# First cross attention of a decoder: row scatters a pair later, and the last pair's norm ahead of the ranks of the two pairs left

## The diff under test

The scatters of `Cross0` run one pair later: in the loop's round b POOL scatters pair b-3, where it scattered pair b-2, and two pairs are left for `Experts(0)` where one was; there the last pair's power is now ahead of all of them (it was behind the first transfer). The last pair's statistics are taken inside the loop, right after its addition to x and ahead of `dve_rank_b` of pair 5. The rank of pair 6 moves from the end of `Cross0` into the experts' route, and the norm of pair 7 is applied between the two halves of that rank. The second layer keeps its order.

```diff
@@ Cross0.tensor
                 router_mms(q, 0, B - 2, self.r1)
-                experts[0].pe_rank(q, B - 2, self.r1)
@@ Cross0.vector
+                    if b == B - 1:
+                        ln_stats(q, 2, B - 1)
                     if b > 1:
                         steps([experts[0].dve_rank_b(q, b - 2)], 99)
-                steps([experts[0].dve_rank_a(q, B - 2)], 99)
-                steps([experts[0].dve_rank_b(q, B - 2)], 99)
@@ Cross0.gpsimd
-                    if b > 1:
-                        steps([experts[0].pool_scatter(q, b - 2)], 99)
-                experts[0].rows_out = [experts[0].pool_scatter(q, B - 2)]
+                    if b > 2:
+                        steps([experts[0].pool_scatter(q, b - 3)], 99)
+                experts[0].rows_out = [experts[0].pool_scatter(q, B - 3), experts[0].pool_scatter(q, B - 2)]
@@ Experts.pe_route
+                if L == 0:
+                    self.pe_rank(q, B - 2, self.rl)
                 steps(shared, 4)
                 ln_turn(q, self.ln, B - 1, self.rl)
@@ Experts.dve_route
-                ln_stats(q, self.ln, B - 1)
-                ln_norm(q, self.ln, B - 1, self.base())
+                if L == 0:
+                    steps([self.dve_rank_a(q, B - 2)], 99)
+                else:
+                    ln_stats(q, self.ln, B - 1)
+                ln_norm(q, self.ln, B - 1, self.base() if L else ends(1))
+                if L == 0:
+                    steps([self.dve_rank_b(q, B - 2)], 99)
@@ Experts.gpsimd
-                steps(self.rows_out, self.K - 1)
+                steps(self.rows_out, self.K - 1 if L else 0)
                 ln_pow(q, self.ln, B - 1)
                 steps(self.rows_out, 99)
                 steps([self.pool_scatter(q, B - 1)], 99)
```

## What the kernel has to compute

```python
x = x + _L0_attn_ref(_layernorm(x), ...)
x = x + _L0_xattn_ref(_layernorm(x), mask, ctx_2048, ctx_2048, ...)   # below
x = x + _L0_ffn_ref(_layernorm(x), ...)                               # below
x = x + _L1_attn_ref(_layernorm(x), ...)
x = x + _L1_xattn_ref(_layernorm(x), ctx_2048, ...)
x = x + _L1_ffn_ref(_layernorm(x), ...)

# _L0_xattn_ref: one head of 256; 64 context tokens and the 256 own ones
k, v = concatenate([ctx, x @ wk.T]), concatenate([ctx, x @ wv.T])
out = softmax(q @ k.T / 16) @ v @ wo.T
# _L0_ffn_ref: the best 2 of 8 experts for each token
logits = x @ router_weight.T
top_vals, top_idx = jax.lax.top_k(logits, 2)
gates = softmax(top_vals)
out = sum(gates_e * (silu(a_e) * b_e) @ w_out_e.T) + bias   # (a_e, b_e) = split(x @ w_in_e.T)
```

## The kernel as it stood

| what | value |
|---|---|
| time, median of 3 runs | 1374.08 us (1372.28 to 1375.75) |
| the profiled execution's span | 1377.5 us |
| busy: PE, DVE, ACT, POOL | 84%, 65%, 46%, 42% |
| first cross attention, about | 225 to 321 us of the span |
| from its end to the first slot's product, about | 321 to 349 us |
| `pool_scatter` (L1505), first layer | 32 transfers, median 960 ns, first at 261.9 us, last at 340.0 us |
| chain that ended last, by engine | PE 53%, issue 13%, POOL 11%, ACT 8%, DVE 7%, DMA 5% |
| the chain's share of `POOL xs_scratch L1505`, both layers | 3% |
| the chain's share of `POOL rstd L273`, all stages | 1% |

### One profiled run, no edit

How to read it: one execution, slowest core, us unless ns; L and a number is a source line. 1 busy time by engine, 2 the same in 40 slices (tenths; PEclk the granted TensorE clock), 3 DMA queues, 4 the chain that set the end, 5 groups by cost and what they waited for, 6 DMA issues and landing times.

```text
span 1377.5 us, 24811 instructions
## 1 busy us (share of the span) xinstructions
PE 1154.4 (84%) x7679; PEld 811.0 (59%) x7679; DVE 897.2 (65%) x2501; ACT 632.4 (46%) x1432; POOL 577.2 (42%) x886
## 2 busy tenths in 40 slices
PE   3699989983899999767888587778778778999988
PEld 3577757772466666545666345555556555788855
DVE  4576763665333322277977489999999974656557
ACT  3164653331211111214554389888889861433300
POOL 6143542245511111114655444466655654455510
PEclk8799999996899999969998889988888889999999
DMA  5776644112111111155551110000000004455465
GB/s 135 198 209 158 190 109 160 41 47 93 53 46 47 47 47 47 51 164 152 131 147 42 55 75 1 2 33 33 21 21 25 33 32 142 119 159 158 148 179 144
DMA packets 75805, 127.10 MB, mean 92 GB/s; under 512 B 11703, under 2 KB 59063, under 8 KB 72279
## 3 DMA queue, kind: packets, MB, share of 16 engines
q1 hardware_dynamic: 62142, 95.13, 25.1%
q0 software_dynamic: 10272, 28.39, 5.6%
q10 hardware_dynamic: 3264, 2.01, 0.5%
HBM read 76.97 MB, written 48.13 MB: 91 GB/s over the span
## 4 chain that ended last, share of the span: by engine, by line
PE 53%; issue 13%; POOL 11%; ACT 8%; DVE 7%; DMA 5%; SPq 1%; ACTq 1%; POOLq 0%; DVEq 0%
PE ps L228 15%; PE ps L1174 15%; PE ps L1191 7%; ACT work L1911 5%; POOL work L1945 4%; POOL xs_scratch L1505 3%; PE ps L482 3%; DMA W<-work 2%; PE ps L1159 2%; PE ps L1183 2%; PE ps L495 1%; PE ps L464 1%; DVE work L608 1%; PE ps L300 1%; POOL rstd L273 1%
## 5 line engine op out<-in xcount | busy, mean ns | idle before, releaser
L1174 PE MATMUL ps<-W,work 128*128 x628 | 227.9, 496 | 1.5 <-issue 1.4
L1911 ACT ACTIVATE work<-ps,work 128x512 f32<-128x512 f32 x256 | 205.3, 822 | 41.6 <-POOL work L1945 40.5
L1523 POOL DMA_INDIRECT ys_scratch<-work x118 | 113.1, 958 | 262.3 <-DVE work L1367 117.7
L1849 DVE TENSOR_REDUCE work<-ps 128x1 f32<-128x512 f32 x256 | 172.5, 680 | 15.6 <-PE ps L1756 14.9
L1417 DVE TENSOR_TENSOR work<-work,ps 128x128 f32<-128x128 f32 (+1 forms) x118 | 49.7, 421 | 200.9 <-ACT work L1486 200.4
L608 DVE TENSOR_REDUCE work<-ps 128x2 f32<-128x512 f32 (+1 forms) x192 | 127.4, 685 | 72.3 <-PE ps L464 71.0
L787 POOL TENSOR_SCALAR_AFFINE_SELECT work<-work 128x256 f32<-128x256 f32 (+1 forms) x192 | 92.6, 485 | 158.9 <-ACT work L721 157.1
L1945 POOL TENSOR_SCALAR work<-work 128x1 f32<-128x1 f32 x256 | 100.1, 391 | 128.6 <-DVE work L1849 116.0
L1174 PEld LDWEIGHTS ps<-W,work 128*128 128x128 f32 x628 | 110.9, 191 | 69.1 <-issue 62.7
L721 ACT ACTIVATE work<-ps 128x512 f32<-128x512 f32 x192 | 110.3, 598 | 68.2 <-PE ps L482 67.7
L1756 PE MATMUL ps<-SM,work 128*128 128x512 bf16 x256 | 107.1, 420 | 38.3 <-ACT work L1911 33.5
(11 more groups left out here) (261 smaller groups left out, 2367.2 us busy)
## 6 DMA issues: line engine op xcount, KB each, us to landing
work<-xs_scratch SPq DMA_DIRECT2D x79, 132.0 KB, 2.2
W<-ys_scratch SPq DMA_DIRECT2D x16, 512.0 KB, 3.9
q_parts<-work SPq DMA_DIRECT2D x48, 128.0 KB, 2.0
W<-in_w_in SPq DMA_DIRECT2D x6, 1024.0 KB, 11.4
W<-q_parts SPq DMA_DIRECT2D x15, 384.0 KB
work<-xs_scratch SPq DMA_DIRECT2D x39, 130.0 KB, 2.1
W<-k_parts SPq DMA_DIRECT2D x8, 512.0 KB
W<-in_w_out SPq DMA_DIRECT2D x1, 4096.0 KB, 18.9
```

Of the source, the lines that this page charges most:

```text
L1174: mm = q.e.matmul(PS[bks[c]][:, 0:N], self.XT[s % 2][:, k, :], w[:, k, bass.ds(regs[s] + 512 * c if c else regs[s], N)], start=k == 0, sto ...
L1523: q.e.indirect_dma_start(YS[L], bass.IndirectOffsetOnAxis(ap=self.dst[n % self.NY], axis=0), self.YB[n % self.NY], None).then_inc(*landing ...
L1849: q.e.tensor_reduce(self.mm[:, h:h + 1], PS[banks.of["c1_s", t, h]][:, :], AX, ALU.max, negate=True).then_inc(*up("c1_mx", t, h))
L1911: q.e.activation(self.ee[n // 2 % 3][:, 512 * (h % 2):512 * (h % 2) + 512], PS[banks.of["c1_s", t, h]][:, :], ACT.Exp, bias=self.nb[:, h:h ...
```

## Expected

POOL bounds rounds 3 to 5, PE and ACT round 6, PE the slots; behind the attention the later of scatters and zero-fill side decides. 3.3 + 4.8 = 8.1 us gained, so 1366 us, range 1361.5 to 1371.5 us.

## Timing with the edit

The edit saved 0.54% of the run time.

The changed kernel takes 1370.25 us (median of 10 runs, 1363.41 to 1377.21), the kernel before 1375.27 us in the 10 runs beside it (1371.85 to 1382.12). The ratio is 0.9946 with a 95% interval of [0.9927, 0.9965]: 5 to 10 us faster, 7.4 in the middle; the medians themselves are 5.0 us apart, at the small end. The profiled execution after has a span of 1364.3 us (before 1377.5), and of these 13.2 us 3.7 were there before the change acts. The first product of the cross attention starts at 224.25 us before, at 220.52 after.

A forecast was written before the change was run, and what follows sets the result against it.

The forecast's parts named there:

- The rounds: Cross attention, rounds 3 to 5: no power waits for a scatter, each falls from 12.59 to about 11.5 us, 3.3 us together.
- round 7: Cross attention's round 7: the addition at 319.29 us, held up by a late power, comes about 1.7 us earlier.
- The tail: Behind the attention: last norm some 3.7 us earlier beside round 7's 1.7; gain near 4.8 us, that 1.7 included.
- twelve scatters: POOL behind the attention: run one after the other at about 1.28 us each, from some 321 to 336.5 us.
- the scatters' side: Behind the attention: last scatter ends at 336.5 instead of 341.00 us, a gain of 4.5 us.
- the side of the router, rank and zero fills: Behind the attention, the other side the first slot waits for: gains about 5.4 us; the later side decides.
- The forecast's way to a slower kernel: Twelve scatters crowd with zero fills, lower PE clock in the slots: 1378 us; chance 0.04 for slower by over 0.3%.

## Review

### Why the prediction was right, and which term was too small

The main cause of the gain is POOL's order. Four scatters waited for row numbers that DVE has only at a round's end, and the next round's norm powers stood behind them in the same instruction stream: in one such round their variances were there at 289.66 and 290.93 us, and the powers ran from 292.11. The last pair's power stood behind scatters too, the last of them ending at 327.59 us, but there DVE's late statistics held it as long (variances at 327.56). With the scatters a pair later, so that in the rounds they no longer wait, and with the last power and its statistics put ahead, the rounds gave 5.15 us and the tail, the stretch from the last addition to the first expert slot, 4.16 us by the profiles; the whole kernel went from 1375.27 to 1370.25 us, ratio 0.9946 [0.9927, 0.9965].

**The rounds.** The forecast read from the trace that rounds 3 to 5 lasted 12.6 us behind POOL while round 6 ran at 11.49 us on PE and ACT, and took 11.5 us for all of them. For round 7 it took off the 1.7 us by which a late power had held up DVE's addition. After the change rounds 3 to 6 last 11.5 us each, and round 7 8.53 instead of 10.20 us. Forecast 3.3 + 1.7 = 5.0 us, measured 5.15 us (the first of the slow rounds had taken 12.78 us, the others 12.58 and 12.59). With the scatters moved back from a round's end to the head of that round, ahead of its powers, and all else as changed, the stage from the attention's first product to its last addition took 95.01 us, as before (95.04): POOL then has its old order, and nothing else in the change shortens the rounds. Whether a lag of a pair would help without the new place was not run.

**The tail.** The forecast had the last norm about 3.7 us earlier after the last addition, and POOL's twelve scatters one after the other. The norm came 4.28 us earlier (9.11 to 4.83 us behind the addition). The scatters did run one after the other, from 313.92 to 329.21 us, and the last one released the first load. The gain was 4.16 us, where the forecast's 4.8 less the 1.7 of round 7 left 3.1.

The term that was mis-sized is this one. The prediction gave the scatters' side 4.5 us and the side of the router, rank and zero fills 5.4 us, let the later of the two decide, and put down 4.8 without working out which one ends later; less the 1.7 of round 7 these are 2.8, 3.7 and 3.1 us. The scatters' side did gain 2.91 us (the last one's end went from 21.71 to 18.80 us behind the last addition). But before, the load did not hang on scatters. It hung on the last zero fill, which landed at 344.07 us, 24.78 us behind the last addition and 3.07 us after the last scatter's end. Now it hangs on the scatter's landing at 331.14 us, 20.73 us behind the last addition and 1.93 us after the scatter's end. The later landing, taken in each kernel, came 4.05 us earlier, which is nearly the whole 4.16; neither side's own gain nor a figure between them is what counts. The zero fills' side itself gained about 4.4 us where 3.7 were forecast, as the norm that it starts from came 0.6 us earlier than forecast.

**Both parts of the change were needed for the tail.** With the last norm's new order alone, the kernel took 1375.34 us (ratio 1.0008), because pair 5's scatters still came ahead of the last power. With the scatters' move alone it gained 5.25 us by stages (ratio 0.9963), the rounds and nothing more. The two sum to 5.5 us, together they give 9.3. With the whole change but the last power put back behind pair 5's four scatters, the norm went 8.99 us behind the last addition and 0.62 of the tail's 4.16 us were left: DVE's early statistics are worth little unless POOL takes the power at once. The reverse, the power ahead of all scatters with the statistics as late as before, was not run. With the scatters' move alone the variances came at 316.47 us and the power started at 318.06, so by an estimate from that trace its place alone could bring the norm at most 1.6 of the 4.28 us.

**What could have taken it back.** The forecast's way to a slower kernel was scatters that crowd with the zero fills, and a lower PE clock in the slots than before. Neither took the gain. The scatters kept about their 1.27 us spacing but for one of 1.62 us beside the zero fills, and the load waited for them only 0.4 us longer than for the zero fills. PE starts the first slot at a granted clock of 0.50 (1.2 GHz) in both kernels, after waiting 7.6 us for the load, and the slots take 231.6 us in both. So in the two profiled executions the gain reached the end.

**The time itself.** Forecast 1366 us from a base of 1374.08, a ratio of 0.9941; measured 0.9946. The median of 1370.25 us lies in the range of 1361.5 to 1371.5 us, 1.25 us below its upper edge, although the stages gained 9.3 us where 8.1 were forecast. That the time came out so near is in part luck: runs of one kernel differ by more than 10 us, the medians are 5.0 us apart where the middle of the interval is 7.4, and with the last power put back behind pair 5's scatters the median was 1368.21 us, lower than with the whole change. The times show that the change gains, and that the tail's part gains with the rounds as before (ratio 0.9976 [0.9959, 0.9993]); how much each part gave is read from the stages.

### What to carry to other kernels

In a stream that keeps program order, put work that others wait for ahead of transfers that themselves wait for late data; a transfer moved from the end of one round to the head of the next is still in front, and gained nothing here (95.01 against 95.04 us). Where two branches meet at a wait, write down when both land, before and after, and take the difference of the later ones. When two edits remove two obstacles in the same queue, try each alone before crediting either: here one alone gave 0.3 us, and 4 us in company.

### What the runs showed of the hardware

A scatter on POOL mostly occupies the engine for 0.96 us (the longest of the twelve 1.31), 1.27 us from one to the next, whether four or twelve follow each other. Its row ends well before its data have landed: the last one's row ends at 329.21 us, and its transfer released the load at 331.14 us. The Trainium skill says of this, on its page "Perfetto Trace Analysis", section "DMA Instruction — SWDGE (GPSIMD)", that the profiler's end for such an instruction is the end of the descriptor generation and not that of the data; the trace agrees, with 1.93 us between them. From issue to landing it took 2.89 us for 128 rows of 1,040 bytes, with zero fills beside it.

The spread between executions begins ahead of the change. In the six profiled executions the cross attention's first product starts anywhere from 218.81 to 224.25 us on the same instructions. One cause could be seen. A set of 16 matrix products of the first attention, some 19 us into the span, took 5.33 us at a granted clock of 0.70 before, and 3.72 us at 1.00 after; the timelines and granted clock of the two kernels:

```profile
19.70 5.33 PE L228 MATMUL ps<-xnT,SM 128*128 128x256 f32 x16 [2.54 <-ACT xnT L306]
19.70:25.10 5.40, 5.33 (x16) 4.08 (x16) 1.19 (x3) 0.87 (x3) 5.27 (x2) 0.70 0.46 159
```

```profile
18.31 3.72 PE L228 MATMUL ps<-xnT,SM 128*128 128x256 f32 x16 [2.54 <-ACT xnT L306]
18.30:23.70 5.40, 3.72 (x16) 2.96 (x16) 1.19 (x3) 1.33 (x4) 5.27 (x2) 1.00 0.47 160
```

In the second row of each, the columns are the stretch, its length, the busy time (and count) of PE, PE's weight loads, DVE, ACT and POOL, the granted clock, the transfer engines' share and GB/s. Such a difference of 1.6 us has nothing to do with the change, and a comparison by one span each would have credited it.
